# Window attention with top-32 selection: queries masked per strip, row-group scores, stationary values, the denominator from the selected scores

## The diff under test

Stage a makes four copies of the queries of a strip, scaled by a head mask, on ScalarE right from PSUM (`a_qe`), and writes these to DRAM; keys and values go to tensors of their own (`k_d`, `v_d`). The masks are for heads modulo four: a group of 32 partitions holds four heads. `pool_spread` is gone. `sp_gather` takes the indices from SBUF (`t_i`) and issues nine transfers a region. `pe_scores` has four matmuls with 32 rows each, from partitions 0 to 31 and 32 to 63 in turn into two banks, each with 256 keys moving. The selection is the same but for its last maximum, which has a semaphore of its own (`b_top`). `act_sum` takes the exponential of the 32 selected scores with an accumulator output, the denominator; `pool_inverse` inverts it on GpSimd; `pool_mask` works in four pieces and multiplies the mask by the inverse. `pe_values` has 16 columns of values stationary and 128 queries of `b_pT` moving, and writes the channels of each head pair to a group of 32 partitions of `o_ps`; `act_values` copies them into `b_at`, which stays in SBUF: c0 adds it to the lepe convolution with two matmuls of a spread output weight (`att`). `dve_recip`, `dve_norm`, `pe_out`, `act_out`, `sp_strip`, `idx_d` and `at_d` are gone. In `PLACES` all steps of c0 and c1 stand five slots earlier.

```diff
-VH = 2 * HD + 1
-KV = C + HP * VH
+VH = 2 * HD
+HQ = 4
+GATHER = 16 * (2 * TOPK + 1)
...
                 sp.wait_ge(a_pool, s + 3)
-                sp.dma_start(q_d[bass.ds(s * NWIN, NWIN)].rearrange("w c t -> c w t"), a_qk[i][0:C]).then_inc(put, 16)
-                sp.dma_start(kv_d[bass.ds(s * NWIN, NWIN), :, 0:C].rearrange("w c t -> c w t"),
-                             a_qk[i][C:128]).then_inc(put, 16)
+                sp.dma_start(k_d[bass.ds(s * NWIN, NWIN)].rearrange("w c t -> c w t"), a_qk[i][C:128]).then_inc(put, 16)
...
+                sp.wait_ge(a_ev, 5 * s + 13)
+                sp.dma_start(q_d[bass.ds(s * NWIN, NWIN)].rearrange("w c h t -> c w (h t)"),
+                             a_qe[i][:].rearrange("c w h t -> c w (h t)")).then_inc(put, 16)
...
                 pe.matmul(a_ps[:, 0:STRIP], k["wqkv"][:, 0:128], a_xT[i][:, :], start=True, stop=True).then_inc(a_full, 1)
-                pe.wait_ge(a_ev, 4 * s + 10)
+                pe.wait_ge(a_ev, 5 * s + 13)
...
                 act.activation(a_qk[i][:].rearrange("c w t -> c (w t)"), a_ps[:, 0:STRIP], ACT.Copy).then_inc(a_ev, 1)
+                for h in range(HQ):
+                    last = act.activation(a_qe[i][:, :, h, :], a_ps[0:C, 0:STRIP].rearrange("c (w t) -> c w t", w=NWIN),
+                                          ACT.Copy, scale=k["head"][0:C, h:h + 1])
+                last.then_inc(a_ev, 1)
...
-            if r % NWIN == 0:
-                sp.wait_ge(t_out[(r // NWIN) % 2], 16 * (tau + r // SLOTS) + 32)
+            got, win = b_in[slot], r % NWIN
+            if win == 0:
+                sp.wait_ge(t_idx, tau * 2 + r // NWIN + 3)
                 alone(sp)
             sp.wait_ge(b_pv, reg + 1)
             alone(sp)
-            best = [sp.value_load(idx_d[bass.ds(reg, 1), j:j + 1], min_val=0, max_val=REG - 1) for j in range(TOPK)]
+            _, best = nc.values_load_multi_w_load_instructions(t_i[(r // NWIN) % 2][win:win + 1, 0:TOPK], engines=[sp.engine],
+                                                               min_val=0, max_val=REG - 1)
             for j in range(TOPK):
                 src = sp.snap(best[j] + b * REG)
                 half = (j % 2) * RTOK
-                sp.dma_start(b_kv[slot][half:half + RTOK, j // 2, :],
-                             kv_d[bass.ds(src, 1)].rearrange("a p c -> (a p) c")).then_inc(got, 16)
-            for half in (0, C):
-                sp.dma_start(b_q[slot][half:half + C, :], q_d[bass.ds(reg, 1)].rearrange("a c t -> (a c) t")).then_inc(got, 16)
+                sp.dma_start(b_k[slot][:, j, :], k_d[bass.ds(src, 1)].rearrange("a c t -> (a c) t")).then_inc(got, 16)
+                sp.dma_start(b_v[slot][half:half + RTOK, j // 2, :], v_d[bass.ds(src, 1)].rearrange("a t c -> (a t) c")).then_inc(got, 16)
+            sp.dma_start(b_q[slot][:].rearrange("c h t -> c (h t)"),
+                         q_d[bass.ds(reg, 1)].rearrange("a c h t -> (a c) (h t)")).then_inc(got, 16)
+            if win == NWIN - 1:
+                sp.sem_inc(t_used, 1)
...
-            for half in range(2):
-                for t in range(HP):
-                    head = half * NHEAD + 2 * t
-                    last = pe.matmul(s_ps[half][:, t * 128:(t + 1) * 128],
-                                     b_qe[r % 2][:, head:head + 2, :].rearrange("c h t -> c (h t)"),
-                                     b_kv[r % RING][:, :, 0:RTOK], start=True, stop=True)
+            for t in range(2):
+                for g in range(2):
+                    part = slice(32 * g, 32 * g + 32)
+                    last = pe.matmul(s_ps[g][:, t * NKEY:(t + 1) * NKEY],
+                                     b_q[r % RING][part, 2 * t:2 * t + 2, :].rearrange("c h t -> c (h t)"),
+                                     b_k[r % RING][part, :, :].rearrange("c j t -> c (j t)"), start=True, stop=True)
...
-                    dve.max(out=b_v8[p][:, t, 8 * rnd:8 * rnd + 8], in_=src[:, t, :]).then_inc(chain, 1)
-                if rnd == rounds - 1 and ready is not None:
-                    dve_recip(dve, tau, ready)
+                    top = dve.max(out=b_v8[p][:, t, 8 * rnd:8 * rnd + 8], in_=src[:, t, :])
+                    if (rnd, t) == (rounds - 1, HP - 1):
+                        top.then_inc(b_top, 1)
+                    else:
+                        top.then_inc(chain, 1)
...
+        def act_sum(act, tau, r):
+
+            reg, p = tau * SLOTS + r, r % 2
+            act.wait_ge(b_prob, reg + 1)
+            act.wait_ge(b_top, reg + 1)
+            act.activation(b_nm[p][:, :], b_v8[p][:, :, 0], ACT.Copy, scale=-1.0).then_inc(b_neg, 1)
+            act.wait_ge(b_neg, reg + 1)
+            for t in range(HP):
+                last = act.activation(b_x8[:, t, :], b_v8[p][:, t, :], ACT.Exp, bias=b_nm[p][:, t:t + 1],
+                                      accum_out=b_den[p][:, t:t + 1])
+            last.then_inc(b_sum, 1)
...
+        def pool_inverse(pool, tau, r):
+
+            reg, p = tau * SLOTS + r, r % 2
+            pool.wait_ge(b_sum, reg + 1)
+            alone(pool)
+            pool.tensor_tensor(out=b_rec[p][:, :], in0=b_den[p][:, :], in1=k["mone"][:, 0:HP], op=ALU.pow).then_inc(b_inv, 1)
+
         def pool_mask(pool, tau, r):
             reg, p = tau * SLOTS + r, r % 2
+            pool.wait_ge(b_inv, reg + 1)
+            alone(pool)
             pool.wait_ge(b_sel, reg + 1)
             alone(pool)
-            pool.tensor_scalar(out=b_r[p][:, :, :], in0=b_r[p][:, :, :], scalar1=GONE, scalar2=None,
-                               op0=ALU.is_le).then_inc(b_msk, 1)
+            for t in range(HP):
+                last = pool.tensor_scalar(out=b_r[p][:, t, :], in0=b_r[p][:, t, :], scalar1=GONE, scalar2=b_rec[p][:, t:t + 1],
+                                          op0=ALU.is_le, op1=ALU.mult)
+            last.then_inc(b_msk, 1)
...
+            for half in range(2):
+                pe.wait_ge(b_ptc, 2 * reg + half + 2)
+                alone(pe)
                 for c in range(2):
-                    last = pe.matmul(o_ps[:, t * VH:(t + 1) * VH],
-                                     b_pT[t // 2][:, (t % 2) * 256 + c * 128:(t % 2) * 256 + (c + 1) * 128],
-                                     b_kv[r % RING][:, c, C + t * VH:C + (t + 1) * VH], start=(c == 0), stop=(c == 1))
+                    for t in (2 * half, 2 * half + 1):
+                        col = (t % 2) * 256 + c * 128
+                        last = pe.matmul(o_ps[32 * t:32 * t + VH, 0:128], b_v[r % RING][:, c, t * VH:(t + 1) * VH],
+                                         b_pT[half][:, col:col + 128], start=(c == 0), stop=(c == 1))
             last.then_inc(b_pv, 1)
...
+                    pe.matmul(h_ps[0:C, 0:STRIP], lepe_tap[0:C, 4, :], c_cor[i][:], start=False, stop=False)
+                    pe.wait_ge(b_att, NWIN * (s + 1) + 1)
+                    alone(pe)
+                    for j in range(2):
+                        last = pe.matmul(h_ps[0:C, 0:STRIP], k["att"][:, j, :], b_at[i][:, j, :, :], start=False, stop=(j == 1))
...
-                ("c0", 0): 83.1, ("c0", TURN): 83.5, ("c0", TURNED): 83.68, ("c0", 2): 86.66, ("c0", GATE): 87.05,
+                ("c0", 0): 78.1, ("c0", TURN): 78.5, ("c0", TURNED): 78.68, ("c0", 2): 81.66, ("c0", GATE): 82.05,
...
                         if on:
+                            act_sum(act, b, r)
                             act_exp(act, b, r)
...
                         if on:
+                            pool_inverse(pool, b, r)
                             pool_mask(pool, b, r)
```

More of the change, by code:

```diff
@@ L130, in program @@
         b_v8 = [sb(f"b_v8{i}", [128, HP, KSEL]) for i in range(2)]
+        b_x8 = sb("b_x8", [128, HP, KSEL])
         b_nm = [sb(f"b_nm{i}", [128, HP]) for i in range(2)]
+        b_den = [sb(f"b_den{i}", [128, HP]) for i in range(2)]
+        b_rec = [sb(f"b_rec{i}", [128, HP]) for i in range(2)]
         b_pT = [sb(f"b_pT{i}", [128, 512]) for i in range(2)]
[L133 to L136, removed]
+        b_at = [sb(f"b_at{i}", [128, 2, RH, W]) for i in range(2)]
         def buffers(n):
@@ L163, in program @@
         c_row = [sb(f"c_row{i}", [128, RH, PW]) for i in range(2)]
[L164 removed]
+        c_cor = [sb(f"c_cor{i}", [C, RH, W]) for i in range(2)]
         c_hm = [sb(f"c_hm{i}", [128, RH + 2, PW], BF16) for i in range(2)]
@@ L477, in dve_select @@
             dve.sem_clear(chain)
[L479 to L506 removed]
+        def act_sum(act, tau, r):
[8 more added lines that the diff above has]
+            last.then_inc(b_sum, 1)
+        def act_exp(act, tau, r):
+            p = r % 2
             for t in range(HP):
@@ L1102, in _ @@
                 alone(sp)
-                for i in range(2):
-                    sp.wait_ge(t_out[i], 16 * TURNS + 16)
-                    alone(sp)
-                    sp.wait_ge(b_out[i], 16 * TURNS + 16)
-                    alone(sp)
             @block.tensor
@@ L1128, in turn @@
                         steps(pe, "pe", n, lo, r, fs, 0.2, 0.4)
```

(15 more changed lines are left out.)

197 lines of the change are left out of this document (54 added, 143 removed).

## The computation

```python
# B, H, W, C = 8, 56, 56, 64; NH, NWIN, TOPK = 8, 7, 4; 49 regions of 64 positions per image
q, k, v = split(qkv_w @ layernorm(x) + qkv_b)
q_r, k_r = means of q and k over each region
idx_r = top_k(q_r @ k_r, 4)                     # 4 regions for each region
key_g, val_g = keys and values of those 4 regions   # 256 positions
attn = (q * C ** -0.5) @ key_g                  # per head (8 channels): 64 queries x 256 keys
score, index = top_k(attn, 32)                  # 32 of 256 keys for each query
a_g = softmax(score)
out = a_g @ val_g[index] + depthwise_conv3x3(v) + lepe_b
x = x + out_w @ out + out_b
```

## The kernel as it stood

| | before |
|---|---|
| time, median of 3 runs | 6992.14 us (6990.91 to 6999.84) |
| span of the profiled execution | 6996.9 us |
| instructions | 144425 |
| VectorE (DVE) busy | 6258.5 us, 89% |
| TensorE (PE) busy | 5469.8 us, 78% |
| GpSimd (POOL) busy | 4062.8 us, 58% |
| ScalarE (ACT) busy | 3507.3 us, 50% |
| mean granted TensorE clock | 0.748 |

### Profiler output for the unedited kernel

One profiled execution on the slowest core, in us unless ns is written; L12 is line 12 of the kernel. 1 busy time (PEld: TensorE's weight loads), 2 busy tenths in 40 slices (PEclk: granted clock), 3 DMA queues, 4 the chain that ended last, 5 costly groups with the idle time before them and its releaser, 6 DMA issues. The chain is left out here.

```text
span 6996.9 us, 144425 instructions
## 1 busy us (share of the span) xinstructions
PE 5469.8 (78%) x30242; PEld 4119.1 (59%) x30242; DVE 6258.5 (89%) x25629; ACT 3507.3 (50%) x7250; POOL 4062.8 (58%) x2812
## 2 busy tenths in 40 slices
PE   4777788887878777887878787878878787777777
PEld 2665566565656565665656565656656565656654
DVE  3999999999989999999989999998999999999941
ACT  1344455555545455555545555554545555555543
POOL 2555656565656566565656566565656566656542
PEclk9667777777777787777777777777767777777777
DMA  2111111111111111111111111111111111111100
GB/s 56 28 30 33 29 29 32 30 33 31 33 30 33 27 33 29 32 31 30 33 30 33 27 34 29 35 28 30 33 30 33 30 30 26 28 27 28 30 15 13
DMA packets 501061, 212.34 MB, mean 30 GB/s; under 512 B 339456, under 2 KB 495744, under 8 KB 500096
## 3 DMA queue, kind: packets, MB, share of 16 engines
q1 hardware_dynamic: 500096, 201.91, 12.8%
HBM read 145.29 MB, written 56.37 MB: 29 GB/s over the span
## 5 line engine op out<-in xcount | busy, mean ns | idle before, releaser
L515 POOL TENSOR_SCALAR b_r<-b_r 128x1024 f32<-128x1024 f32 x392 | 1089.2, 2778 | 1491.1 <-DVE b_r L472 1483.2
L472 DVE MATCH_REPLACE8 b_r<-b_v,b_r 128x256 f32<-128x256 f32 x4704 | 1871.2, 409 | 0.0
L467 DVE MAX8 b_v<-b_r 128x8 f32<-128x256 f32 x4704 | 1641.8, 411 | 0.0
L805 POOL TENSOR_TENSOR c_h<-c_h,c_cb 128x448 f32<-128x448 f32 x672 | 762.9, 1136 | 1083.0 <-ACT c_cb L782 1061.1
L536 PE MATMUL pT_ps<-k_ident,b_e 128*128 128x128 f32 x3136 | 644.7, 343 | 603.2 <-ACT b_pT L544 589.5
L536 PEld LDWEIGHTS pT_ps<-k_ident,b_e 128*128 128x128 f32 x3136 | 489.5, 181 | 885.7 <-issue 849.5
L438 PE MATMUL s_ps<-b_kv,b_qe 128*128 128x128 f32 x6272 | 970.5, 321 | 22.1 <-POOL b_qe L424 22.1
L438 PEld LDWEIGHTS s_ps<-b_kv,b_qe 128*128 128x128 f32 x6272 | 962.3, 242 | 22.9 <-issue 22.9
L558 PEld LDWEIGHTS o_ps<-b_kv,b_pT 128*128 128x128 f32 x6272 | 872.5, 221 | 168.8 <-issue 168.5
L558 PE MATMUL o_ps<-b_kv,b_pT 128*128 128x17 f32 x6272 | 883.8, 285 | 107.5 <-ACT b_at L585 97.5
L522 POOL TENSOR_TENSOR b_e<-b_e,b_r 128x1024 f32<-128x1024 f32 x392 | 923.3, 2355 | 38.1 <-ACT b_e L508 37.8
(11 more groups left out here) (147 smaller groups left out, 8548.8 us busy)
## 6 DMA issues: line engine op xcount, KB each, us to landing
b_kv<-kv_d SPq DMA_DIRECT2D x1568, 33.0 KB, 2.0
b_q<-q_d SPq DMA_DIRECT2D x784, 16.0 KB, 1.9
c_win<-vpad_d SPq DMA_DIRECT2D x56, 145.0 KB, 2.8
c_hm<-cpad_d SPq DMA_DIRECT2D x56, 145.0 KB, 2.3
kv_d<-a_v SPq DMA_DIRECT2D x56, 119.0 KB, 2.6
vpad_d<-a_vT SPq DMA_DIRECT2D x56, 116.0 KB, 2.3
c_win<-vpad_d SPq DMA_DIRECT2D x56, 116.0 KB, 2.7
c_row<-vpad_d SPq DMA_DIRECT2D x56, 116.0 KB, 2.5
```

What stands on the lines that cost most here:

```text
L467: dve.max(out=b_v8[p][:, t, 8 * rnd:8 * rnd + 8], in_=src[:, t, :]).then_inc(chain, 1)
L472: last = dve.match_replace(out=b_r[p][:, t, :], in_to_replace=b_v8[p][:, t, 8 * rnd:8 * rnd + 8], in_values=src[:, t, :], imm_value=GONE)
L515: pool.tensor_scalar(out=b_r[p][:, :, :], in0=b_r[p][:, :, :], scalar1=GONE, scalar2=None, op0=ALU.is_le).then_inc(b_msk, 1)
L805: pool.tensor_tensor(out=D["h"][g % 2][:, :], in0=D["h"][g % 2][:, :], in1=D["cb"][g % 2][:, :], op=ALU.mult).then_inc(S["hc"], 1)
```

## Expected

VectorE was taken to come first, with the TensorE-ScalarE chain deciding part of each strip. Middle strips -236, the other 16 -54, after the last selection -20, before the first +15: -295, giving 6697 us; range 6530 to 6950.

## Measured

The edit saved 7.9% of the run time.

The changed kernel takes 6444.65 us (median of 4 runs, 6430.46 to 6450.28), the kernel before 6995.15 beside it: ratio 0.921, 95% interval 0.919 to 0.923.

What follows compares the result with a forecast made beforehand.

Steps and rivals of the forecast that it cites:

- The forecast of TensorE's tiles: Score and value matmuls on TensorE: change taken as -1.2 us a region, between +0.45 (serial) and -2.1 (parallel).
- Tiles fully side by side: Rival, 22%: row and column groups overlap fully on TensorE, 3.6 us a strip more gained, 40 times: 6553 us.
- one after another: Rival, 13%: TensorE's small tiles do not overlap, +1.65 us in four slots, 6.6 a strip: 6961 us.
- The other 16 have no such stretch, their normaliser alone goes: Strips outside the 40 middle ones: only VectorE's normaliser is saved, 3.4 us a strip, -54 us in all.
- c_z's long instruction: VectorE's 112x4 tensor_scalar, 4.377 us beside GpSimd's mask: most should go, counted as nothing (bounds 0 and -4.2 a strip).
- slot 1: Second of a strip's seven regions: lepe convolution, att matmuls and stage a's step 4; ScalarE late, forecast 22.4 us.
- The late stretch: Slots 0 to 3 of a middle strip, where ScalarE and TensorE set the pace: 65.8 us up to c_p.
- The tail: After the last selection: five slots fewer -36 us, VectorE work returning beside the selection, net -20 (bounds -36 and 0).
- The front: Before the first selection: ten strips of stage a carry 1.7 us more each, taken as +15 us.
- changes of mode: TensorE switching between tile sizes: 0.044 us each, four a region, 0.2 us a region.
- the slow rival: Rival, 12%: fewer, smaller matmuls lower TensorE's granted clock; gain used up at 0.65, 7190 us at 0.60.
- Its slack hides both: GpSimd, 58% busy, loses the spread; its added inverse and four-piece mask were to cost no time.

Runs made afterwards that it cites:

- e8: Changed kernel with all score matmuls on one row group and all value matmuls into one column group, issued group by group; 6883.01 us.
- e2: Changed kernel with all steps of both layers five slots later, the order of the kernel before; 6478.91 us.
- e4: Changed kernel without the denominator: no exponentials of the 32 selected scores, no inverse, mask in one operation; 6451.1 us.
- e6: Changed kernel with the mask as one operation again, still behind the inverse, weights not divided; 6457.25 us.
- e7: Changed kernel with an operation of the old spread's size put back on GpSimd between mask and product; 6531.34 us.
- e9: Changed kernel with GpSimd's product of the attention ahead of its products of the experts (c_h) in each slot; 7019.36 us.
- e5: Kernel before without GpSimd's spread of the queries; masking of the queries left out, matmuls kept; 6784.08 us.
- e3: Changed kernel with its pairs of tiles issued group by group, for scores and values; 6437.4 us.

## Review

### Why the prediction was wrong

**The forecast of TensorE's tiles failed first.** "No row has two small tiles at once; I take -1.2" was 2.4 a region, at the end that the rival "Tiles fully side by side" held. The Trainium skill (TensorE: Matmul & The Clock Gate, Part 3: Packing small matmuls), which was named for that rival, has small matmuls on different tiles run concurrently; the rows of e8 against the changed kernel agree (4.62 us a region against 2.33). From one after another to side by side the prediction had 2.55 x 4 = 10.2 us in a middle strip; e8 shows 119.4 - 110.7 = 8.7, and 438 us in all. That e8's strip is only 1.2 us under that of the kernel before says how little the other parts bring in the middle without it.

**The last nine strips failed second.** "The other 16 have no such stretch, their normaliser alone goes" was 3.4 us a strip and is 11.5. That c_z's long instruction would shrink had been seen and priced (bounds 0 and -4.2), but only for strips in which ScalarE rules; where VectorE rules, every microsecond counts. It was also more than c_z's one instruction: spread, later mask and pieces took 7.8 us a strip of the 12.6 between the kernel before and the changed one (strips 47 to 54). In the middle the same freeing is visible (held 12.5 to 4.1). VectorE's busy time falls there from 4491.59/40 = 112.3 to 100.2 us a strip, and the waits take back only 2.2 of these 12.1 (gaps 8.3 to 10.5). In e8 VectorE is busy for 101.0 us a strip, and the gaps are 18.4: without the tiles side by side the waits take back nearly all, as the prediction said of slot 1. The two failed terms thus belong together: in this order it is the shorter chain that let VectorE's shorter work count.

**The late stretch was right in kind, not in its sum.** Slots 0 to 3 are where ScalarE is late. But measured from the end of slot 0's selection, and then from one start of act_sum (b_nm) to the next, on average over the middle strips, they last 18.0, 20.5, 10.7 and 14.3 us, where 16.05, 22.4, 14.4 and 13.0 were forecast: errors of -3.7 to +2.0 that partly cancel. The 1.45 us of an early start in slot 0 are not seen: act_sum starts 0.3 us behind the selection's end. Up to c_p it is 63.5 us for 65.8, and the rest of the strip 47.2 for 48.5. The side-by-side rival had 62.2 and 48.5; that its strip, 114.3 - 3.6 = 110.7, meets the measured one is therefore partly chance. Two waits in a row, for the product and for c_p, end the stretch, and the forecast had one.

**Small terms.** act_sum: 2435.63 to 2436.96 is 1.33 us, 1.3 taken. The four copies: 121.8 us busy over 56, 2.2, at the upper bound of 1.7 to 2.2. The att matmuls: 96.2/56 = 1.7, forecast 1.9. The front: +14.4 for +15. The tail: five slots are 33 us by e2, forecast 36; the 16 that were to come back are not seen. The 0.2 us a region for changes of mode can't be seen: 2.33 is under the 2.5 of side-by-side tiles without them. The clock is 0.73 in the middle, as before 0.74, so the slow rival did not come. "Its slack hides both", of GpSimd, holds for the work that was added, as e4 and e6 take it out and gain nothing, but the slack is not free: 1.9 us more a region cost 87 us (e7), and another order of its queue 575 (e9). The range left out the lower end for the side-by-side rival with anything added to it; its 6553 less 73 and 23 for the two other stretches is 6457.

### What to carry over

Price small matmuls on different row and column groups as running side by side, and give that the likeliest place unless a row speaks against it. Cost a freed resource stretch by stretch: it is paid in full where its own engine sets the pace, and elsewhere as far as the waits for the other engines leave it, which the same change may shorten. And when taking away the wait that ends last changes nothing, look for the next wait on the same path and take both.

### What was not expected of the hardware

A VectorE instruction of four elements a partition, met by GpSimd's mask, stayed until GpSimd's run of mask, spread and product, which had no gap, was over (4.88 us); with the spread gone it took 0.69 on average (e5). Not every one that meets a mask is held: in e4 25 of 49 took 0.17 us. The mask in four pieces of two operations takes 4.51 us where one operation on the same 1024 columns takes 2.77. An exponential of 32 columns with an accumulator shows two records, of 0.31 and 0.19 us. Whether tiles of different groups were issued in turn or group by group made no difference (e3), though only one neighbour in three changes its group then.
